# Last stage of a decoder: magnitude taken before the norm's factor is known, and 40 unread identity products on TensorE

**Profiler page.** How to read it: one execution, slowest core, us unless ns; L and a number is a source line. 1 busy time by engine, 2 the same in 40 slices (tenths; PEclk the granted TensorE clock), 3 DMA queues, 4 the chain that set the end, 5 groups by cost and what they waited for, 6 DMA issues and landing times.

```text
span 647.8 us, 8135 instructions; the slowest of 8 cores (636.8 to 647.8 us)
## 1 busy us (share of the span) xinstructions
PE 584.7 (90%) x2619; PEld 437.3 (67%) x2619; DVE 476.1 (73%) x742; ACT 412.8 (64%) x738; POOL 395.9 (61%) x355
## 2 busy tenths in 40 slices
PE   2899888889999999988878999999999999999675
PEld 1587563378878888766766768787777778786332
DVE  3488658723869673887796988888898888894574
ACT  4578455869677746456677676858677676765334
POOL 0346564128757443166489999998879999664200
PEclk9999999988889889999899999999999999999969
DMA  8914653358875662645225444443424232226000
GB/s 244 274 48 93 157 139 118 82 144 288 243 260 166 195 210 78 130 72 82 70 50 57 94 73 111 73 110 73 98 51 95 54 68 61 58 72 229 0 1 32
DMA packets 34392, 73.74 MB, mean 114 GB/s; under 512 B 5840, under 2 KB 11920, under 8 KB 33712
## 3 DMA queue, kind: packets, MB, share of 16 engines
q1 hardware_dynamic: 34352, 73.24, 43.6%
HBM read 62.41 MB, written 4.92 MB: 104 GB/s over the span
## 4 chain that ended last, share of the span: by engine, by line
PE 47%; DVE 10%; POOL 9%; ACT 4%; DMA 4%; issue 3%; SPq 0%; DVEq 0%; POOLq 0%; ACTq 0%
PE pair_o L2358 7%; PE pair_o L2341 6%; PE pair_t L2444 3%; PE pair_g L108 2%; PE pair_g L110 2%; PE pair_g L109 2%; POOL scan_state L1809 2%; POOL scan_y L1825 2%; PE pair_s L108 2%; DMA wq_dram<-ternary_quant 2%; DVE scan_state L2111 2%; PE pair_s L110 2%; PE pair_s L2329 2%; PE pair_s L2328 2%; PE pair_s L109 2%
## 5 line engine op out<-in xcount | busy, mean ns | idle before, releaser
L2111 DVE TENSOR_TENSOR_SCAN scan_state<-scan_da,scan_state 128x512 f32<-128x512 f32 x64 | 105.2, 1644 | 17.6 <-POOL scan_state L1809 10.0
L1809 POOL TENSOR_TENSOR scan_state<-scan_u,scan_rows_b 128x512 f32<-128x512 f32 x64 | 92.9, 1452 | 0.0
L1825 POOL TENSOR_TENSOR scan_y<-scan_y,scan_state 128x256 f32<-128x256 f32 x64 | 72.0, 1126 | 5.0
L1823 POOL TENSOR_TENSOR scan_state<-scan_state,scan_rows_c 128x256 f32<-128x256 f32 x64 | 53.1, 829 | 32.6 <-DVE scan_state L2111 32.6
L2358 PE MATMUL pair_o<-pair_pt,pair_v 128*128 128x256 f32 x256 | 63.2, 391 | 0.5 <-DVE X L2106 0.5
L2025 ACT COPY pair_pt<-pair_t 128x512 f32<-128x512 f32 x64 | 37.2, 583 | 33.8 <-PE pair_t L2444 33.8
L2093 DVE TENSOR_REDUCE pair_nmax<-pair_s 128x1 f32<-128x512 f32 x64 | 43.4, 679 | 20.7 <-PE pair_s L2329 20.7
L2358 PEld LDWEIGHTS pair_o<-pair_pt,pair_v 128*128 128x128 f32 x256 | 48.5, 196 | 8.3 <-issue 1.9
L2341 PE MATMUL pair_o<-pair_wo,pair_ot 128*128 128x512 f32 x112 | 53.7, 603 | 0.0
L1905 ACT ACTIVATE pair_probs<-pair_s,pair_nmax 128x512 f32<-128x512 f32 x64 | 43.9, 686 | 10.8 <-DVE pair_nmax L2093 10.8
L114 POOL TENSOR_TENSOR pair_w<-base,pair_w 128x384 fp32r<-128x384 f32 (+1 forms) x32 | 44.5, 1394 | 7.5 <-DVE pair_qn L2171 7.5
(11 more groups left out here) (396 smaller groups left out, 1712.6 us busy)
## 6 DMA issues: line engine op xcount, KB each, us to landing
ternary_abs<-in_ffn_w SPq DMA_DIRECT2D x24, 352.0 KB, 5.4
ternary_raw<-in_ffn_w SPq DMA_DIRECT2D x24, 352.0 KB, 6.6
down_raw<-in_ffn_w SPq DMA_DIRECT2D x16, 512.0 KB, 6.1
base<-in_pair_w SPq DMA_DIRECT2D x8, 576.0 KB, 5.3
wq_dram<-ternary_quant SPq DMA_DIRECT2D x24, 176.0 KB, 3.8
base<-in_ffn_w SPq DMA_DIRECT2D x16, 256.0 KB, 3.8
scan_rows_b<-bc_dram SPq DMA_DIRECT2D x16, 256.0 KB, 6.0
pair_wo<-in_pair_w SPq DMA_DIRECT2D x8, 512.0 KB, 6.4
```

What stands on the lines that cost most here:

```text
L1809: pool.tensor_tensor(st[:, m % 3], g.u[:, ct], rows_b[:, n % NROW], ALU.mult).then_inc(s["dbu"], 1)
L1823: pool.tensor_tensor(own, own, rows_c[:, n % NROW], ALU.mult).then_inc(s["z"], 1)
L1825: pool.tensor_tensor(g.y[:, ct], g.y[:, ct], own, ALU.add).then_inc(s["y"], 1)
L2111: dve.tensor_tensor_scan(st[:, n % 3], da[:, n % 2], st[:, n % 3], 0.0, ALU.mult, ALU.add).then_inc(s["scan"], 1)
```

**Timings so far.**

| what | value |
|---|---|
| time, median of 3 (lowest to highest) | 653.75 us (652.36 to 677.04) |
| profiled execution, its own time | 649.65 us |
| its span, slowest core (core 2) | 647.8 us |
| spans of the 8 cores | 636.8 to 647.8 us |
| mean granted TensorE clock, dies 0 and 1 | 0.948 and 0.974 |
| TensorE busy over the span | 584.7 us (90%) |
| VectorE busy over the span | 476.1 us (73%) |
| TensorE in 608.5 to 611.3 us of the span | busy 0.07 us, clock 1.00 |
| TensorE in 612.5 to 613.5 us | busy 0.00 us, clock 0.50 |
| TensorE in 625.8 to 630.0 us | busy 4.20 us, clock 0.99 |
| last instruction of VectorE | starts at 642.49 us, takes 0.75 us |

**Reference program.**

```python
def _activation_quant(x):
    scale = 127.0 / jnp.clip(jnp.max(jnp.abs(x), axis=-1, keepdims=True), 1e-05, None)
    xq = jnp.clip(jnp.round(x * scale), -128.0, 127.0) / scale
    return x + jax.lax.stop_gradient(xq - x)
def _bitlinear(x, w):
    return jnp.einsum('bsi,oi->bso', _activation_quant(x), _weight_quant(w))
...
x = x + _L1_xattn_ref(ctx_1024, _layernorm(x, axis=-1), ...)   # gated scan output, 512 features
h = jax.nn.silu(_bitlinear(x, w1)) * _bitlinear(x, w2)          # 512 -> 1408
return _bitlinear(h, w3)                                        # 1408 -> 512
```

**Change tried.** VectorE now subtracts the mean into `h` and takes the largest magnitude of that as soon as the variance is there (`x_largest`), before it waits for GpSimd's power; the factor is multiplied into the maximum and into the scale by two operations on 128x1. So the count of ordered steps goes from 5 to 7 for each tile. The addition of tile 1 now stands behind the rounding of tile 0. On TensorE, `keep_warm` multiplies the f32 identity with itself into a PSUM bank that nobody reads: 14 times ahead of the first turn of the scan output, 4 times ahead of the last group's, and 22 times ahead of the turn of tile 0's integers.

```diff
--- before.py
+++ after.py
@@ -108,6 +108,12 @@
     pe.matmul(out, a[0], b[0], start=start, stop=False)
     pe.matmul(out, a[0], b[1], start=False, stop=False)
     return pe.matmul(out, a[1], b[0], start=False, stop=stop)
+
+
+def keep_warm(pe, g, bank, count):
+
+    for _ in range(count):
+        pe.matmul(bank[:, 0:P], g.ident[:], g.ident[:], start=True, stop=True)
 
 
 def lo_part(engine, out, full, hi):
@@ -1386,7 +1392,6 @@
     rstd, magic = carve("rest", (NTILE,)), carve("rest", (1,))
     xm, xr, xs = (carve("rest", (NTILE,)) for _ in range(3))
     sg = carve("down", (FF1,))
-    xn = carve("down", (D,))
     xq = carve("down", (D,), BF16)
     xt = carve("probs", (NTILE, KD, P), BF16)
     hq = carve("probs", (FF1,), BF16)
@@ -1400,7 +1405,7 @@
     tp, op = sc[0][:].bitcast(BF16), sc[1]
     turned_y = up[0:NOWN]
     mean, X = g.mean, g.X
-    NA, NBS = 5, 3
+    NA, NBS = 7, 3
     groups = [(a // P, size // P) for a, size in sizes]
     turned_to = lambda t, b: gp[b - 1][:].bitcast(BF16) if t and b else tp
     stage = State()
@@ -1485,25 +1490,31 @@
             dve.wait_ge(s["stats"], t + 1)
             dve.bn_aggr(mv[:, t, :], stats[:, t, :]).then_inc(s["var"], 1)
 
+        def x_largest(t):
+
+            dve.wait_ge(s["var"], t + 1)
+            dve.tensor_scalar(h[:, t, 0:D], X[:, t, :], mv[:, t, 0:1], None, ALU.subtract).then_inc(s["a_step"], 1)
+            dve.wait_ge(s["a_step"], NA * t + 1)
+            dve.tensor_reduce(xm[:, t:t + 1], h[:, t, 0:D], AX_X, ALU.max, apply_absolute_value=True).then_inc(s["a_step"], 1)
+
         def x_quant(t):
             one = lambda a: a[:, t:t + 1]
             dve.wait_ge(s["rstd"], t + 1)
-            if t:
-                dve.wait_ge(s["xq"], t)
-            dve.tensor_scalar(xn[:], X[:, t, :], mv[:, t, 0:1], one(rstd), ALU.subtract, ALU.mult).then_inc(s["a_step"], 1)
-            dve.wait_ge(s["a_step"], NA * t + 1)
-            dve.tensor_reduce(one(xm), xn[:], AX_X, ALU.max, apply_absolute_value=True).then_inc(s["a_step"], 1)
             dve.wait_ge(s["a_step"], NA * t + 2)
-            dve.tensor_scalar(one(xr), one(xm), 1e-5, 1.0 / 127.0, ALU.max, ALU.mult).then_inc(s["a_step"], 1)
+            dve.tensor_scalar(one(xm), one(xm), one(rstd), 1e-5, ALU.mult, ALU.max).then_inc(s["a_step"], 1)
             dve.wait_ge(s["a_step"], NA * t + 3)
+            dve.tensor_scalar(one(xr), one(xm), 1.0 / 127.0, None, ALU.mult).then_inc(s["a_step"], 1)
+            dve.wait_ge(s["a_step"], NA * t + 4)
             dve.reciprocal(one(xs), one(xr)).then_inc(s["a_step"], 1)
             dve.tensor_scalar(dq[:, t, :], mean[:, 0:2], one(xr), None, ALU.mult)
-            dve.wait_ge(s["a_step"], NA * t + 4)
-            dve.tensor_scalar(xn[:], xn[:], one(xs), MAGIC, ALU.mult, ALU.add).then_inc(s["a_step"], 1)
             dve.wait_ge(s["a_step"], NA * t + 5)
+            dve.tensor_tensor(one(xs), one(xs), one(rstd), ALU.mult).then_inc(s["a_step"], 1)
+            dve.wait_ge(s["a_step"], NA * t + 6)
+            dve.tensor_scalar(h[:, t, 0:D], h[:, t, 0:D], one(xs), MAGIC, ALU.mult, ALU.add).then_inc(s["a_step"], 1)
+            dve.wait_ge(s["a_step"], NA * t + 7)
             if t:
                 dve.wait_ge(s["t_ps"], t)
-            dve.tensor_scalar(xq[:], xn[:], MAGIC, 127.0, ALU.subtract, ALU.min).then_inc(s["xq"], 1)
+            dve.tensor_scalar(xq[:], h[:, t, 0:D], MAGIC, 127.0, ALU.subtract, ALU.min).then_inc(s["xq"], 1)
 
         def largest(t, b):
             a, size = sizes[b]
@@ -1542,9 +1553,11 @@
 
         x_add(0)
         x_stats(0)
+        x_largest(0)
+        x_quant(0)
         x_add(1)
-        x_quant(0)
         x_stats(1)
+        x_largest(1)
         x_quant(1)
         for b in range(NBANK):
             gated(0, b)
@@ -1563,7 +1576,10 @@
             x_out(t)
 
     def on_tensor(pe):
+        keep_warm(pe, g, gp[0], 14)
         for ct in range(CT):
+            if ct == CT - 1:
+                keep_warm(pe, g, gp[0], 4)
             pe.wait_ge(gs["gated"], ct + 1)
             for t in range(NOWN):
                 last = pe.transpose(turned_y[t][:, ct * P:(ct + 1) * P], g.y[:, ct, t * P:(t + 1) * P], g.ident[:])
@@ -1621,6 +1637,7 @@
                 last = pe.matmul(op[:], ht[:, c, :], wq[2][:, c * D:(c + 1) * D], start=c == 0, stop=c == KF1 - 1)
             return last
 
+        keep_warm(pe, g, gp[0], 22)
         turn_x(0)
         products(0, 0)
         products(0, 1)
```

**Effect.** Run time stayed within half a per cent, down by 0.25%.

The kernel with the change takes 652.10 us (median of 18 runs) against 653.45 us before (median of 18): the ratio is 0.9975, with a 95% interval of 0.9967 to 0.9984. That is 1.6 us, with 1.0 to 2.2 us as bounds. The kernel was faster by a measurable amount, and by less than the 2.7 us of the sum. The ratio and its interval compare undisturbed executions alone, so they need not be the quotient of the two medians.

What follows compares the result with a forecast made beforehand. Only the last 37 us were touched, bound by a chain of waits through VectorE's rounding of tile 0, TensorE's gate and up products and the gated products' rounding; 653.1 less 2.7 gave 650.4, predicted 650.5 us, range 648.0 to 653.7.

Steps and rivals of the forecast that it cites:

- the sum: Whole kernel: undisturbed times near 653.1 us before, less 2.7 us from the last stage, give 650.4 us.
- The earlier magnitude: VectorE's rounding of tile 0: subtraction and maximum go ahead of the power's end, so the integers come about 0.8 us earlier.
- the price of the steps on 128x1: VectorE's rounding of tile 0: two more tiny steps give back about 0.3 us.
- The clock in the front: TensorE, last stage: with the holes filled by identity products, the clock was expected to stay at 1.00.
- The products at full clock: TensorE's products that ran at 0.50: their 5.1 us become about 2.8 us.
- The price of an identity product: TensorE's holes: 0.15 us each, so 14 take 2.1 us and 22 take 3.3 us, delaying nothing.
- VectorE takes a part of the gain: Tile 1's rounding ends near 623.0 and only then can VectorE gate tile 0, whose maximum comes near 627, not 629.7.
- The second half, unchanged, ends about 2.7 us earlier: Last stage behind the maximum of tile 0: unchanged in itself, it ends about 2.7 us earlier.
- The strongest way to the other side: TensorE: identity products don't hold the clock, take 0.3 us or more each, 22 end at 620.8; kernel takes 654.5 us.

**Why the prediction was right in direction and range, and too high in its sum.**

The kernel became 1.6 us faster (ratio 0.9975, 0.9967 to 0.9984), and 2.7 us had been summed. The time of 652.1 us lay in the range of 648.0 to 653.7 us. The main cause is the clock of TensorE. With its three idle stretches filled, the gate and up products ran at full clock (four of them in 0.86 us instead of 1.71 us), and the last stage, from the start of VectorE's last addition of the stage before (the anchor, from which times are counted below where the text says so) to the end of its own last addition, went from 33.48 us on the mean of eight cores to 31.45 us. But on five of the eight cores the clock then fell for 3.41 us in the down products of the second tile, which gave 1.7 us back; those stages took 33.12 us. The mean gain of stage was 1.0 us in one profile and 1.2 us in a second one, at the low end of the interval of the time, which is 1.0 to 2.2 us.

**The earlier magnitude: right, somewhat smaller.** It was said that tile 0's integers would come 0.8 us earlier, since the subtraction and the maximum no longer wait for the power. They came 0.62 us earlier. 0.14 us of that is not the magnitude's: it comes from the turns of the scan output at full clock, ahead of it. The magnitude alone gave 0.47 us. What was too small is the price of the steps on 128x1: from the maximum's end to the start of the scaling they took 0.93 us (617.52 to 618.45) instead of 0.42 us (617.92 to 618.34), so 0.5 us more and not 0.3. That the power ends no later than the maximum was right, but only by 0.04 us, since GpSimd's step ahead of the power took 0.50 us beside VectorE's subtraction instead of 0.22 us. With the clock held, the early magnitude shortens the stage by 0.25 us, since with the identity products alone the cores whose clock held in the tail took 31.70 us and with both parts 31.45 us.

**The clock in the front: right.** It was expected to stay at 1.00 through the filled holes, and did on all 32 cores profiled with all 40 products in place. To hold the clock through the front takes all the holes: without the 22 products it fell in or just behind the third hole and the stage took 32.86 us on the mean; with the 22 alone it fell in or just behind the first two, and they ran at 0.50 for a time, so that the first real product began 1.3 to 2.6 us late. But this stage took 32.33 us on the mean, no longer than with all 40 products (32.49 and 32.28 us), because its clock fell on no core in the tail. So the 18 products of the first holes gain nothing on the mean as long as the tail is left as it is. The products at full clock were right too: 5.1 us of them had been taken to become 2.8 us, 2.3 us less, and from the first gate and up product to the last TensorE took 10.05 us (core 1) instead of 12.45 us (core 2 before). The Trainium skill, page "TensorE: Matmul & The Clock Gate", Part 1, says that the default is the throttled state and that activity releases it; the trace agrees, as the clock rose only behind dense work, real or not, and the 22 unread products alone brought it from 0.50 to 1.00.

**The price of an identity product: wrong, by luck without harm.** It was taken from the turns of the same shape, 0.15 us each, so that the 22 would take 3.3 us and end 1.0 us ahead of the integers. But an f32 product stands as two records in the trace where a turn is one: 28 records for 14 calls. It cost 0.23 us, and the 22 took 5.1 us. They ended with the integers, and the turn started 0.06 us behind these. A few more of them would have been on the path.

**VectorE takes a part of the gain: right.** Tile 1's rounding was expected to hold back the first gating. On the profiled core 2 the scaling of tile 0's gated values started 2.5 us earlier after the anchor (18.53 us against 21.02), where 2.7 was said, and tile 1's rounding ended 14.04 us after it and not at the 13.7 us that had been said. The chain of waits there goes through VectorE, no longer through the products.

**One core stood for eight: this took 0.5 us from the sum.** The low stretch before the change ended 14.1 to 17.3 us after the anchor, by core. On core 2, from which all rows were read, it ended at 16.6 us, later than on six others, and its stage took 33.94 us against a mean of 33.48 us. Against core 2 a stage whose clock holds in the tail is 2.5 us shorter, against the mean 2.0 us.

**"The second half, unchanged, ends about 2.7 us earlier": the step that failed.** The second half was not unchanged. Because the products end 2.85 us earlier and the rounding only 2.0 us earlier, TensorE is idle 3.3 us of the 7.4 us between its last gate and up product and tile 1's down products, where it had been idle 2.65 us of 6.6. No single gap there is longer than 1.55 us. On five of eight cores the clock fell about 28 us after the anchor, and the seven last products took 2.73 us instead of 1.52 us on core 2. With these gaps filled by 11 more products no core had the fall, and all eight took 31.44 us. In all, the fall came on 14 of the 24 cores on which the front had run at full clock and the tail was left as it was, and on none of the 32 cores where the front had been slow. Which of the 24 it strikes is nothing that these cores did in the stage: the milestones of one kernel agree within 0.03 us up to the fall. It goes with the instants at which the clock of a core changes, which are whole multiples of 3.41 us apart and can be counted back from the fall at the end of the program. All 14 had such an instant between 0.05 us before and 0.70 us behind the start of the second tile's first down product, and none of the ten others had. Among cores with an instant there, 14 of 14 fell with the sparse tail, none of 8 with the tail of a slow front (idle 2.65 of 6.59 us) and none of 2 with the filled gaps. So the sparse tail is the cause, though the filling was put to the test on two cores only, and no run moved the instants against the work. The Trainium skill, page "TensorE: Matmul & The Clock Gate", Part 1, says that the activity window is free-running and doesn't reset when the kernel starts; the traces agree in so far as the instants lie differently from core to core in one and the same kernel.

The strongest way to the other side, identity products at 0.50 that end late, is real but needs an open first hole: it was seen only when the 14 and the 4 products of the first two holes were taken away, at 0.40 us a product, and the stage was still 1.15 us shorter than before on the mean.

What stays open: the time gained 1.6 us where the stage gained 1.0 to 1.2 us on the mean. The interval of the time reaches down to 1.0 us, and the slowest of eight cores need not gain what the mean gains, but no run separates these.

**What to carry to other kernels.**

Work that nobody reads can be cheaper than an idle TensorE, if it ends before the real work is ready, and its price has to be read from the same instruction at the same type, not from a turn of the same shape. Such filling has to be judged to the end of the program: a stage that gets shorter on TensorE but not on the other engines leaves TensorE sparser behind it, and there the clock can fall anew. And where the clock's low stretches begin and end at other times on each core, a sum is to be made on the mean of the cores, with their spread, not on the one that the page shows.

**What the runs showed of the hardware.**

- The low stretches of the last stage that ended inside it lasted 3.41, 6.83, 10.24 or 13.65 us, nothing between, and all changes of the clock on one core there, the last fall of the program included, were whole multiples of 3.41 us apart. Where these instants lay against a sparse stretch went with whether the clock fell behind it: 14 of 14 cores against 0 of 10.
- The clock fell in the tail after a stretch in which TensorE was busy 4.1 of 7.4 us and never idle for more than 1.55 us. I had looked for falls only behind long idle stretches, as the 5.2 us one.
- An f32 product of 128x128 by 128x128 stood as two records of 0.12 us at 1.00 and of 0.20 us at 0.50, and the turn by the same identity as one of about 0.15 us. At 0.50 it slowed by 1.7, not by 2.
- A GpSimd operation on 128x1 took 0.50 us beside a VectorE subtraction on 128x512 and 0.22 us without it.
